# Two residual buffers with fixed roles in the recurrent layer, and a smaller GpSimd descriptor reservation

### Which function is being tuned?

```python
def attn(x, W, b):
    params = jnp.einsum('btc,dc->btd', x, W) + b
    gates, values = jnp.split(params, 2, axis=-1)
    gates, values = jax.nn.sigmoid(gates), jnp.tanh(values)
    _, hidden = jax.lax.associative_scan(lambda a, b: (b[0] * a[0], b[0] * a[1] + b[1]),
                                         (gates, values), axis=1)
    return hidden

def ffn(x, w_fc, w_proj):                     # 5120 hidden columns
    h = jnp.einsum('bsd,hd->bsh', x, ternarize_weight(w_fc))
    h = jnp.square(jax.nn.relu(h))
    return jnp.einsum('bsh,dh->bsd', h, ternarize_weight(w_proj))

x = x + _layernorm(attn(_layernorm(x), W, b))
x = x + _layernorm(ffn(_layernorm(x), w_fc, w_proj))
```

### What does the change do?

Each row tile of a chunk has a buffer of its own, `xr` for the first and the new `xrb` (8 KB in each partition) for the second. Loads into the first are put at slot 9 of the chunk before its use, where they were behind slot 15; loads into the second at slot 1, where they were at slot 8. The uses stay in slots 4 and 11. A load waits for the store and the normalisation of the tile that used the same buffer one chunk earlier. The buffer over the slabs is gone, and with it the wait of the first three slab loads for the second tile of chunk 0. The reservation for GpSimd's DMA descriptors is set to 4096 bytes where it was left at its default.

```diff
--- before.py
+++ after.py
@@ -230,7 +230,7 @@
                 for b in range(4, 8):
                     last[b] = ("join", k, int(p[1]))
 
-    BACK = {3: "s0", 4: "t0", 5: "q0", 7: "s1 n0", 8: "x1", 11: "t1", 12: "q1", 14: "n1"}
+    BACK = {1: "x1", 3: "s0", 4: "t0", 5: "q0", 7: "s1 n0", 11: "t1", 12: "q1", 14: "n1"}
 
     def back_slot(k, j):
         if j < 3:
@@ -447,6 +447,8 @@
                 step(PREP, (k, j) > (2, 0))
             elif j in (1, 2, 6, 9, 10, 13, 14, 15):
                 step(PREP)
+            if j == 9:
+                back_do(k, "x0")
             if end and j in (11, 13):
                 do("wq_in", (j - 11) // 2)
             gemm1(k, j)
@@ -456,7 +458,6 @@
                 step(PREP)
             if twice:
                 step(PREP, 2)
-        back_do(k, "x0")
     drain(PREP)
 
 
@@ -533,7 +534,7 @@
 
 
 def build_program():
-    nc = bass.Bass("TRN2", target_bir_lowering=False)
+    nc = bass.Bass("TRN2", target_bir_lowering=False, dynamic_dma_scratch_size=4096)
 
     x_d = nc.dram_tensor("x", [T // P, P, C], F32, kind="ExternalInput").ap()
     w_d = nc.dram_tensor("W", [NP, 2, 2, P, 8 * P], F32, kind="ExternalInput").ap()
@@ -590,9 +591,7 @@
         pc_b = [sb(cp, f"pc{i}", [P, HH, P], BF16) for i in range(3, NPC)]
         cp.close()
         cw = contextlib.ExitStack()
-        sb(cw, "gap0", [P, 12 * 1024], FP8)
-        xr2 = sb(cw, "xr2", [P, C], F32)
-        sb(cw, "gap1", [P, 12 * 1024], FP8)
+        sb(cw, "gap0", [P, 32 * 1024], FP8)
         hTx = sb(cw, "hTx", [P, NX, CHA], F32)
         cw.close()
         cf = contextlib.ExitStack()
@@ -602,6 +601,7 @@
         wx2 = sb(cf, "wx2", [P, 2, 3, 1024], QDT)
         cf.close()
         sb(est, "below", [P, 39 * 1024], FP8)
+        xrb = sb(est, "xrb", [P, C], F32)
 
         pt = contextlib.ExitStack()
         for i in range(4):
@@ -698,11 +698,8 @@
 
             return (xs[n - 1], xne[n - 1]) if 0 < n < EARLY else (xin, xn)
 
-        def xr_nth(k, tt):
-            return TA * k + tt if k else 1
-
         def rows_buf(k, tt):
-            return (xr2, 1) if (k, tt) == (0, 1) else (xr, 0)
+            return ((xr, xrb)[tt], tt)
 
         def slab_of(m):
             return (NW_IN + m) % 3
@@ -782,8 +779,6 @@
                         if m < 3:
                             p.wait_ge(s_wgate, DONE_W)
                             p.wait_ge(s_wvalue, DONE_W)
-                            p.wait_ge(d_x1[1], 16)
-                            p.wait_ge(s_norm3, w("norm3", 0, 1))
                         elif m < 83:
                             p.wait_ge(s_abs, m - 2)
                         elif m < 163:
@@ -859,10 +854,7 @@
                             "p (a b) -> p a b", a=HH)).then_inc(d_pc[i], 16)
                     elif what == "res4_in":
                         t, = at
-                        if t == 1:
-                            p.wait_ge(d_x1[1], 16)
-                        else:
-                            p.wait_ge(d_x1[0], 16 * xr_nth(t // TA, t % TA))
+                        p.wait_ge(d_x1[t % TA], 16 * (t // TA + 1))
                         for i in range(2):
                             if t:
                                 p.wait_ge(d_out[i], 16 * t)
@@ -1076,7 +1068,7 @@
                         e.scalar_tensor_tensor(
                             out=nm2[:, row:row + 1], in0=sm["mv2"][:, 0:1], scalar=-1.0, in1=s1["rs2"][:, :],
                             op0=ALU.mult, op1=ALU.mult).then_inc(s_join, 1)
-                        p.wait_ge(d_xr[other], 16 if other else 16 * xr_nth(k, tt))
+                        p.wait_ge(d_xr[tt], 16 * (k + 1))
                         for j in range(4):
                             c = slice(512 * j, 512 * j + 512)
                             e.scalar_tensor_tensor(
@@ -1205,7 +1197,7 @@
                                 p.wait_ge(s_add, w("add", q, g, add))
                                 if w("hst%d" % i, *user) > 1:
                                     p.wait_ge(d_hs[i], 16 * (w("hst%d" % i, *user) - 1))
-                                p.wait_ge(d_x1[0], 16 * xr_nth(NA - 1, TA - 1))
+                                p.wait_ge(d_x1[0], 16 * NA)
                                 p.wait_ge(s_norm3, w.count["norm3"])
                                 e.scalar_tensor_tensor(
                                     out=hst_of(q, i)[:, 2 * c - 2:2 * c, :, :].rearrange("p a s b -> p (a s b)"),
@@ -1480,9 +1472,8 @@
                         p.wait_ge(s_wgate, DONE_W)
                         p.wait_ge(s_wvalue, DONE_W)
                         if k:
-                            before = (k, 0) if tt else (k - 1, TA - 1) if k > 1 else (0, 0)
-                            p.wait_ge(d_x1[0], 16 * xr_nth(*before))
-                            p.wait_ge(s_norm3, w("norm3", *before))
+                            p.wait_ge(d_x1[tt], 16 * k)
+                            p.wait_ge(s_norm3, w("norm3", k - 1, tt))
                         e.dma_start(out=buf[:, :], in_=x_d[k * TA + tt]).then_inc(d_xr[other], 16)
                     elif what == "join":
                         k, tt = at
```

### Where does the old version spend its time?

The page is one execution under the profiler, slowest core; times in us unless marked ns, Lnnn a source line. Parts: engine busy times, 40 slices in busy tenths (PEclk is TensorE's granted clock), DMA queues, the critical chain, the costliest instruction groups (busy, mean ns, idle before and its releaser), DMA issues.

```text
span 3072.6 us, 55714 instructions; the slowest of 8 cores (3049.1 to 3072.6 us)
## 1 busy us (share of the span) xinstructions
PE 2967.6 (97%) x21060; PEld 2072.7 (67%) x21060; DVE 1656.2 (54%) x2449; ACT 1193.4 (39%) x1871; POOL 325.9 (11%) x518
## 2 busy tenths in 40 slices
PE   6899999889999999999999999999999999999997
PEld 5788889778888845877878778784444444444443
DVE  3465556667777467223867566223444544544454
ACT  4456665445445366554545544331111111111111
POOL 0011111111111111111111111110000000000000
PEclk9999999999999999999999999999999999999999
DMA  8889998887888797555566674229333332333331
GB/s 282 262 259 285 257 271 252 209 236 227 232 222 254 209 296 218 172 176 153 177 187 174 196 190 133 69 91 317 122 98 107 125 125 98 115 128 106 107 117 69
DMA packets 295497, 562.61 MB, mean 183 GB/s; under 512 B 141760, under 2 KB 187968, under 8 KB 281152
## 3 DMA queue, kind: packets, MB, share of 16 engines
q1 hardware_dynamic: 259360, 399.64, 45.9%
q0 software_dynamic: 35872, 159.40, 15.1%
HBM read 372.85 MB, written 154.66 MB: 172 GB/s over the span
## 4 chain that ended last, share of the span: by engine, by line
PE 77%; DMA 11%; DVE 5%; issue 3%; SPq 2%; ACT 2%; POOL 1%; DVEq 0%; ACTq 0%; POOLq 0%
PE psB L1002 15%; PE psA L1002 15%; PE psA L920 15%; PE psA L986 10%; PE psB L986 10%; PE psA L959 7%; DMA xnT<-xn 4%; PE psB L959 3%; PE psB L945 1%; DMA slab<-W 1%; DMA xr<-W 1%; DVE st L1065 1%; DVE st L1013 1%; DMA xr<-x 1%; DMA pc<-h_s 1%
## 5 line engine op out<-in xcount | busy, mean ns | idle before, releaser
L920 PE MATMUL psA<-xnT,wt 128*128 128x256 bf16 x8192 | 925.5, 275 | 35.6 <-DMA xnT<-xn 26.9
L920 PEld LDWEIGHTS psA<-xnT,wt 128*128 128x128 bf16 x8192 | 807.5, 99 | 137.0 <-issue 38.3
L1002 PE MATMUL psA<-w,hs 128*128 128x512 fp8e4 x1600 | 351.2, 379 | 0.9 <-DVE hs L1227 0.9
L1002 PE MATMUL psB<-w,hs 128*128 128x512 fp8e4 x1600 | 351.2, 379 | 0.0
L1057 DVE TENSOR_TENSOR_SCAN hTr<-gt,hTr 128x256 f32<-128x256 f32 x246 | 181.3, 742 | 303.0 <-ACT hTr L1348 302.0
L1002 PEld LDWEIGHTS psA<-w,hs 128*128 128x128 bf16 x1600 | 156.5, 98 | 189.9 <-issue 1.3
L1002 PEld LDWEIGHTS psB<-w,hs 128*128 128x128 bf16 x1600 | 156.5, 98 | 188.8
L959 PE MATMUL psA<-xn1T,wq 128*128 128x512 bf16 x1088 | 237.8, 379 | 1.9 <-ACT zb L1421 1.9
L1343 ACT ACTIVATE gt<-psA,bT_sb 128x256 f32<-128x256 f32 x256 | 120.4, 470 | 246.2 <-PE psA L920 234.3
L1366 ACT ACTIVATE slab<-slab 128x1024 f32<-128x1024 f32 x160 | 168.9, 1055 | 114.6 <-DMA slab<-wfc 91.2
L986 PE MATMUL psA<-xn1T,wq 128*128 128x256 bf16 x1792 | 206.2, 273 | 1.3 <-ACT zb L1400 1.0
(11 more groups left out here) (110 smaller groups left out, 3270.0 us busy)
## 6 DMA issues: line engine op xcount, KB each, us to landing
slab<-wfc SPq DMA_DIRECT2D x160, 512.0 KB, 6.9
slab<-wpj SPq DMA_DIRECT2D x160, 512.0 KB, 5.0
pc<-h_s SPq DMA_DIRECT2D x64, 640.0 KB, 6.1
h_s<-hst_b POOLq DMA_DIRECT2D x140, 256.0 KB, 3.3
xr<-x POOLq DMA_DIRECT2D x32, 1024.0 KB, 8.8
x_s<-xr POOLq DMA_DIRECT2D x32, 1024.0 KB, 8.5
xb<-x_s SPq DMA_DIRECT2D x64, 512.0 KB, 4.8
out<-xb POOLq DMA_DIRECT2D x62, 512.0 KB, 3.2
```

The lines of the kernel that those rows point to most:

```text
L920: mm = e.matmul(bank[:, role * CHA:(role + 1) * CHA], wt[:, j, role, ct * P:(ct + 1) * P], xnT[k % 2][:, ct, :], start=(ct == 0), stop=(ct ...
L1002: mm = e.matmul(bank, rows[:, ht, :], w7[m, c][:, ht, :], start=(ht == 0), stop=(ht == HH - 1))
```

### How long did it take before?

| What | Value |
|---|---|
| time, median of 3 runs | 3068.87 us |
| range of the 3 runs | 3061.08 to 3574.69 us |
| span of the profiled execution, slowest core | 3072.6 us |
| spans of its 8 cores | 3049.1 to 3072.6 us |
| TensorE busy | 97% of the span |
| VectorE / ScalarE / GpSimd busy | 54% / 39% / 11% |
| GpSimd's DMA queue | 35872 packets, 159.40 MB |

### What was expected?

The prediction took TensorE to bound the kernel where the change acts. Its gains of 8 us (waits for the sum), 3 us (transposed rows) and 4 us (slabs and clock) made 15 us, from 3069 to 3054 us, within 3036 to 3072 us.

### Faster or slower?

The edit cost 1.3% of the run time.

The changed kernel is slower: its time is 1.0131 times that of the kernel before, with a 95% interval of 1.0089 to 1.0174. Two of its four runs took 3107.03 and 3117.04 us, three of the four of the kernel before 3061.08 to 3078.57 us. (In the other executions the cores of one die, or of both, ran at a lower clock for a reason outside the program; such runs are left out of every ratio and every comparison of times, but not of the medians.) The profiled execution took 3117.04 us, with a span of 3115.5 us on its slowest core, core 1, and mean granted TensorE clocks of 0.984 to 0.990 on the eight cores, where the kernel before had 0.990 to 0.993.

A forecast was written before the change was run, and what follows sets the result against it.

The forecast's parts named there:

- TensorE loses 8.6 to 11 us in each 120 us stretch: Recurrent layer: TensorE is busy 111.38 and 108.94 of 120 us in the stretches read; only these gaps can shrink.
- VectorE's wait for the late residual, 38.7 us, goes almost wholly: Recurrent layer: two buffers were to remove VectorE's 38.7 us in 8 waits for a load that GpSimd issued late.
- TensorE gets 8 us of its 16.8 us of waits for VectorE's sum back: TensorE's 10 waits for VectorE's sum: 8 of 16.8 us were to go, since not all follow a late load.
- The pressure on the DMAs is about the same, as the bytes are the same and one load moves from slot 8 to 1, the other from behind slot 15 to 9.: DMAs beside the transposed rows: unchanged bytes and the two moved loads were to leave the pressure about the same.
- The transposed rows come 3 us sooner, as VectorE is less late: TensorE's 26.9 us wait for transposed rows: 3 us were to come back where the residual had made VectorE late.
- 4 us from freed slab loads and a better clock: First slabs no longer wait for chunk 0, and the clock drops less after fewer stalls: 4 us together.
- The smaller descriptor reservation stays hidden: Feed-forward stores on GpSimd, 0.75 us each in 140 issues: longer issue was to hide behind 779.9 us of idle time.
- The way to a slower time that the prediction named: GpSimd holds DMAs until earlier ones land: 2 us per row tile, about 3133 us; slower by over 2%: chance 0.04.

### Why was the prediction wrong?

The forecast was 3054 us within 3036 to 3072 us, a little faster; the two runs that can be compared took 3107.03 and 3117.04 us, slower by 1.31% (0.89% to 1.74%).

The main cause is the place of one load. The residual rows of each chunk's first tile, 1 MB, are now loaded at slot 9, which GpSimd reaches 3.8 us ahead of the critical DMA: the one that transposes the second tile of the normalised rows, on which the next chunk's multiplication waits. That DMA was issued no later than before (40.0 us after the chunk's first sigmoid in both), but it took 19.5 us from issue to landing where it took 15.2 us, and TensorE's wait for it rose from 14.7 to 52.6 us (means over the eight cores). With this load alone put back behind slot 15, and all the rest of the change kept, two runs took 3059.75 and 3059.86 us, where the fastest run of the kernel before on the same chip took 3075.69 us. With the load left at slot 9 but cut to 64 KB, order and waits unchanged, the ratio was 0.9864 (0.9795 to 0.9934) and the wait 8.0 us. So it is the bytes in flight that do it, and neither the issue nor a wait. Where the two transfers hold each other up, in the DMA engines or in memory, the runs don't tell apart.

The Trainium skill has a statement that fits this in "DMA: Bandwidth & Descriptors", section "Issuing engines are not separate DMA queues": DMAs started by different engines end up on the same 16 DMA engines and interleave there. The traces agree with it: the load is issued by GpSimd and the transposing DMA by SyncE, and with the load cut from 1 MB to 64 KB the transposing DMA went from 19.5 to 13.5 us.

Step by step:

- **TensorE loses 8.6 to 11 us in each 120 us stretch.** This holds for the two stretches that were read. In the five others from 150 to 990 us TensorE was idle for 2.6 to 8.7 us.
- **VectorE's wait for the late residual, 38.7 us, goes almost wholly.** It did, to 4.3 us on the slowest core, and GpSimd's wait for the store from 55.5 to 5.0 us. But GpSimd's wait had not caused VectorE's. With both buffers and both loads at their old places, GpSimd waited for no store and VectorE waited as long as before (37.3 us in the mean, 35.7 before). Nearly all of VectorE's wait was for second tiles, so the load moved to slot 1 took it away. The move of the first tile's load to slot 9, which did the harm, had next to nothing to cure: one wait of 5.1 us before and one of 4.3 us after, on the slowest core.
- **TensorE gets 8 us of its 16.8 us of waits for VectorE's sum back.** It got 1.9 us on the slowest core, 14.9 us being left, and 1.7 us in the mean of the cores. As they stayed when the loads came in time, most of them had not followed a late load. The term was four times too large, but this would only have turned a small gain into a smaller one.
- **The pressure on the DMAs is about the same, as the bytes are the same and one load moves from slot 8 to 1, the other from behind slot 15 to 9.** This is the step that failed. The count of bytes held, 562.61 MB in both. But the swap took away a load that was issued 8.1 us ahead of the critical DMA, and took 8.7 us to land, so that little of it was left in flight. In its stead it put one that is issued 3.8 us ahead, and the critical DMA took 4.3 us longer. Between slots 8 and 9 GpSimd's list holds two small operations for the next row's normalisation, which wait for VectorE; with the load before them, at slot 8, the kernel took 1.0036 times the time before (0.9977 to 1.0095). I read slots as places in time, and did not ask where a slot falls on the engine that issues.
- **The transposed rows come 3 us sooner, as VectorE is less late.** TensorE's wait for them went up by 35.7 us on the slowest core and by 37.9 us in the mean. A late VectorE had not held these rows up: the critical DMA was issued 40.0 us after the chunk's first sigmoid with VectorE's waits and without them. The sum had nothing for a rise, though this wait was already the largest of TensorE's and came from a DMA under load.
- **4 us from freed slab loads and a better clock.** The clock went the other way, from 0.991 to 0.984 on the slowest core, and multiplications behind a stall were slow: 5.47 us for 32 after the one stall looked at, 3.49 us for 32 without one. Of the 48.6 us lost in chunks 2 to 14, 37.9 us are the wait; that most of the remaining 10.7 us is the clock is argued from these rows and not shown apart. The freed slab loads brought nothing that can be seen: the part ahead of chunk 2 took 176.5 us before and 175.8 us after.
- **The smaller descriptor reservation stays hidden.** It did. Alone it gave a ratio of 0.9966 (0.9945 to 0.9987), and the stores of the feed-forward layer still cost 0.75 us each. The way to a slower time that the prediction named, GpSimd holding its DMAs back for want of descriptor space, is thus not what happened.

The stretch from chunk 2 to 14 lost 48.6 us, but the spans of the cores grew by 38.7 us in the mean (3059.2 to 3097.9), as the part behind it, with the feed-forward layer, was 9.3 us shorter (2074.3 to 2065.0). It was as short with the smaller reservation alone (2065.3 us) and in four of the other kernels, all of which have that reservation, but 2073.3 us in a fifth that has it too, the one with first tiles at slot 9 and second tiles at slot 8. With one profiled execution of each, the runs don't say what shortens it.

### What carries over to other kernels?

Before a load is moved, find the DMA that the bounding engine waits for, and see on the issuing engine's own timeline what the move puts into the microseconds just ahead of it: an equal number of bytes is not equal pressure. A wait on an engine that doesn't bound the kernel (here 38.7 us on VectorE) may be worth almost nothing when it goes: TensorE's waits for VectorE's sum fell by 1.7 us. And a load that is moved along with the cure, without a wait of its own to take away, can lengthen the one DMA that has no slack. A second buffer by itself brought nothing here (1.0018 with both loads at their old places). It gives freedom to place the loads, and a good use of it is to load where the critical DMA is not in flight, here at slot 1 and behind slot 15: the two comparable runs of that kernel took 3059.75 and 3059.86 us, where the fastest of 19 runs of the kernel before took 3075.69 us.

### What did the runs show of the hardware?

The landing of a transposing DMA from SyncE depends on what plain DMAs from GpSimd move beside it: 13.5 us in the mean with no residual load near it, 19.5 us with 1 MB issued 3.8 us ahead, 22.9 us with two loads of 1 MB ahead. A load of 1 MB at slot 1 did the same to the first tile's transposing DMA, which is issued 3.1 to 3.9 us behind that load: 11.3 to 11.5 us in the mean in the four kernels with that load, 9.4 to 9.8 us in the four without. That one has time to spare, as it lands at least 28 us ahead of the critical one in the changed kernel; the critical one has not: over 13 chunks 4.3 us more of landing are 56 us, and 37.9 us of them became waiting. And a cut of GpSimd's descriptor reservation to 4096 bytes, with 518 instructions on that engine and 159.40 MB through its queue, cost no time: 0.9966 of the time before (0.9945 to 0.9987).
